# Probabilities turned by VectorE and a DRAM scratch, and weighed one unit later

**Profile.** How to read it: one execution, slowest core, us unless ns; L and a number is a source line. 1 busy time by engine, 2 the same in 40 slices (tenths; PEclk the granted TensorE clock), 3 DMA queues, 4 the chain that set the end, 5 groups by cost and what they waited for, 6 DMA issues and landing times.

```text
span 2156.8 us, 36136 instructions
## 1 busy us (share of the span) xinstructions
PE 2107.0 (98%) x12101; PEld 1846.2 (86%) x12101; DVE 1498.6 (69%) x3145; ACT 1045.5 (48%) x2464; POOL 433.2 (20%) x281
## 2 busy tenths in 40 slices
PE   7999999999999999999999999999999999999998
PEld 7888878888888888888888888888888888888886
DVE  6877876766776666766676666667676667666676
ACT  3555534444545444544544544544445445445443
POOL 2111101110531110111152111111125211111013
PEclk9999999999999999999999999999999999999999
DMA  4022021010320100110131101001112111100101
GB/s 157 36 83 88 19 70 40 29 37 22 122 65 29 39 19 29 39 39 29 44 103 57 39 30 38 24 25 39 39 49 77 32 38 39 39 29 29 47 2 59
DMA packets 123527, 100.84 MB, mean 47 GB/s; under 512 B 4384, under 2 KB 102736, under 8 KB 123472
## 3 DMA queue, kind: packets, MB, share of 16 engines
q1 hardware_dynamic: 118992, 85.50, 12.7%
q0 software_dynamic: 4480, 14.68, 2.0%
HBM read 91.77 MB, written 8.39 MB: 46 GB/s over the span
## 4 chain that ended last, share of the span: by engine, by line
PE 87%; DVE 7%; issue 3%; ACT 2%; DVEq 0%; DMA 0%; ACTq 0%
PE q_ps L312 10%; PE q_ps L314 10%; PE q_ps L313 10%; PE scores_ps L357 6%; PE o_ps L312 5%; PE o_ps L314 5%; PE o_ps L313 5%; PE k_ps L312 5%; PE k_ps L313 5%; PE k_ps L314 5%; PE z_ps L312 3%; PE scores_ps L313 3%; PE scores_ps L312 3%; PE scores_ps L314 3%; PE z_ps L314 3%; PE z_ps L313 3%
## 5 line engine op out<-in xcount | busy, mean ns | idle before, releaser
L577 ACT ACTIVATE probs<-probs,least 128x128 f32<-128x128 f32 (+3 forms) x512 | 281.9, 552 | 189.3 <-DVE least L963 189.3
L312 PE MATMUL q_ps<-wv_hi,xT_hi 128*128 128x256 f32 x1024 | 301.8, 295 | 2.0 <-DVE q_lo L790 1.6
L971 DVE TENSOR_SCALAR probs<-probs,rowinv 128x128 f32<-128x128 f32 (+3 forms) x512 | 294.6, 640 | 4.6
L314 PE MATMUL q_ps<-wv_hi,xT_lo 128*128 128x256 f32 x1024 | 291.1, 284 | 0.0
L313 PE MATMUL q_ps<-wv_lo,xT_hi 128*128 128x256 f32 x1024 | 291.0, 284 | 0.0
L645 POOL TENSOR_TENSOR wo_lo<-raw_o,wo_hi 128x1024 fp32r<-128x1024 f32 x32 | 76.6, 2395 | 947.9 <-ACT wo_hi L513 947.9
L524 ACT ACTIVATE k_first<-k_ps,bias 128x128 f32<-128x128 f32 x128 | 47.0, 367 | 428.8 <-PE k_ps L314 428.8
L645 POOL TENSOR_TENSOR wqk_lo<-raw_qk,wqk_hi 128x1024 fp32r<-128x1024 f32 x64 | 153.9, 2404 | 485.1 <-ACT wqk_hi L505 485.1
L963 DVE CUSTOM_DVE_ANT_0 probs<-scores_ps,mask 128x128 f32<-128x128 f32 (+3 forms) x512 | 219.7, 485 | 5.7 <-issue 5.3
L312 PE MATMUL o_ps<-wo_hi,z_hi 128*128 128x512 f32 x512 | 203.8, 398 | 3.1 <-DVE z_lo L1020 1.7
L312 PE MATMUL k_ps<-xT_hi,wqk_hi 128*128 128x512 f32 x512 | 201.2, 393 | 5.2 <-DVE ffn_wT L896 5.2
(11 more groups left out here) (124 smaller groups left out, 4797.3 us busy)
## 6 DMA issues: line engine op xcount, KB each, us to landing
raw_qk<-in_L_attn_W_Q_dram SPq DMA_DIRECT2D x64, 256.0 KB, 2.8
raw_qk<-in_L_attn_W_K_dram SPq DMA_DIRECT2D x64, 256.0 KB, 3.1
raw_v<-in_L_attn_W_V_dram SPq DMA_DIRECT2D x32, 512.0 KB, 3.6
raw_o<-in_L_attn_W_O_dram SPq DMA_DIRECT2D x32, 512.0 KB, 3.3
xn<-in_L_attn_x_dram SPq DMA_DIRECT2D x8, 1024.0 KB, 7.2
xres<-in_L_attn_x_dram POOLq DMA_DIRECT2D x28, 256.0 KB, 3.1
out_dram<-xres POOLq DMA_DIRECT2D x28, 256.0 KB, 2.3
gate<-in_L_attn_x_dram SPq DMA_DIRECT2D x6, 1024.0 KB, 5.5
```

What stands on the lines that cost most here:

```text
L312: nc.tensor.matmul(ps, left_hi, right_hi, start=first, stop=False, skip_group_check=True)
L314: return nc.tensor.matmul(ps, left_lo, right_hi, start=False, stop=last, skip_group_check=True)
L577: e = nc.scalar.activation(probs[:, cols], probs[:, cols], ACT.Exp, bias=least[:, i:i + 1], scale=-1.0, accum_out=rowsum[:, i:i + 1])
L971: ins = nc.vector.tensor_scalar(probs[:, cols], probs[:, cols], rowinv[:, i:i + 1], None, ALU.mult)
```

**Timings so far.**

- time, median of three runs: 2157.5 us
- profiled execution: its own time: 2158.36 us
- its span: 2156.8 us
- TensorE matmul busy: 2107.0 us (98%)
- VectorE busy: 1498.6 us (69%)
- ScalarE busy: 1045.5 us (48%)
- GpSimd busy: 433.2 us (20%)
- granted TensorE clock, mean: 0.992
- moved by DMA: 100.84 MB, 47 GB/s
- chain that ended last: PE 87%, DVE 7%, issue 3%, ACT 2%

**Reference program.**

```python
xn = layernorm(x)                                   # 8 x 512 x 512
q, k, v = (einsum('bpd,hde->bphe', xn, W) + b for W, b in ((W_Q, b_Q), (W_K, b_K), (W_V, b_V)))
scores = where(causal, einsum('bqhe,bkhe->bhqk', q, k) / sqrt(128), -100000.0)
attn = softmax(scores, axis=-1)
z = einsum('bkhe,bhqk->bqhe', v, attn)
s = einsum('bqhe,hed->bqd', z, W_O) + b_O
g = silu(einsum('bsd,od->bso', fp8(xn), fp8(ffn_weight)) + ffn_bias)
out = x + s * g
```

**Patch.** VectorE turns the probabilities in 32x32 blocks into an SBUF tile `turned`; the tile is stored to a DRAM scratch and loaded back in four transfers that exchange the blocks between the four groups of 32 partitions. ScalarE and VectorE split the loaded tile from SBUF, and `weigh_v` of a unit runs in the next unit. The last unit is still turned by TensorE. The multiplication by the inverse sum stays on VectorE. `raw_o`, `ident_b` and `stats` share memory with other tiles, and the lists of the engines are put in a new order.

```diff
+B = 32
+QB = P // B
+PT_AT = [0, 4, 7, 9]
+PT_BLOCKS = 10
+PT_SPLIT = 9
+PT_PIECES = [(0, 4), (4, PT_SPLIT)]
+TURNS = [(0, 0, 1), (1, 0, 2), (2, 0, 2), (2, 2, 1), (3, 0, 2), (3, 2, 2)]
...
+    turned_rows = nc.dram_tensor("turned_rows", [P, QB * PT_BLOCKS * B], F32).ap()
...
+        turned = sb("turned", [QB, PT_BLOCKS, B])
+        pT_hi, pT_lo = sb("pT_hi", [QB, PT_SPLIT * B], F32R), sb("pT_lo", [QB, PT_SPLIT * B], F32R)
...
+        z_blocks = z_ps[:].rearrange("p (i a c) -> p a i c", a=QB, c=B)
...
+            def turn(n, k):
+                u = held(sp, n * 4 + k)
+                wait_apart(sp, turned_done, u + 1)
+                sp.dma_start(turned_rows, turned[:].rearrange("p a x c -> p (a x c)")).then_inc(turned_stored, 16)
+                wait_apart(sp, turned_stored, u * 16 + 16)
+                for b in range(QB):
+                    rows = turned_rows.rearrange("(a k) (b c) -> k a b c", a=QB, b=QB)[:, :, b, :]
+                    sp.dma_start(turned[b * B:(b + 1) * B].rearrange("p a x c -> p a (x c)"), rows).then_inc(turned_loaded, 16)
...
+                    right_hi, right_lo = (p[:, :, PT_AT[j] * B:PT_AT[j + 1] * B].rearrange("p a (i c) -> p a i c", c=B)
+                                          for p in (pT_hi, pT_lo))
+                    product(z_blocks[:, :, j:, :], v_hi[:, b, j, h * E:(h + 1) * E], v_lo[:, b, j, h * E:(h + 1) * E],
+                            right_hi, right_lo, j == 0, False)
...
+                    if not (first and k == 0):
+                        pe.wait_ge(max_done, u * TT)
                     scores(u)
+                    tile = ffn_tile(n, k - 1, early, twice, last)
+                    if tile is not None:
+                        ffn(tile)
                         project_qk(0, nh, nb)
+                    if h == 1 and not first or k == 3:
+                        out_tiles()
                         project_qk(1, nh, nb)
-                    turn_probs(u)
+                    if not (first and k == 0):
+                        owner, pb, ph = (n, (k - 1) // 2, (k - 1) % 2) if k > 0 else (n - 1, 1, 1)
+                        weigh_v(u - 1, pb, ph, owner * 4 + 2 * pb + 2)
                         project_v(1 if k < 2 else 0, h)
-                    weigh_v(u, b, h, n * 4 + 2 * b + 2)
+                    if h == 0 and not (first and k == 0):
+                        out_tiles()
...
+            def split_turned(u):
+                act.wait_ge(turned_loaded, u * (16 * QB) + 16 * QB)
+                nc.scalar.activation(pT_last[:], turned[:, :, PT_SPLIT, :], ACT.Copy)
+                for c0, c1 in PT_PIECES:
+                    nc.scalar.activation(pT_hi[:, :, c0 * B:c1 * B], turned[:, :, c0:c1, :].rearrange("p a x c -> p a (x c)"),
+                                         ACT.Copy).then_inc(pT_hi_done, 1)
...
+            def turn(u):
+                if not (isinstance(u, int) and u == 0):
+                    dve.wait_ge(pT_lo_done, u * 2)
+                for i, j, count in TURNS:
+                    if j == 0:
+                        dve.wait_ge(scaled, u * TT + i + 1)
+                    keys = probs[:, P_AT[i] + j * P:P_AT[i] + (j + count) * P].rearrange("p (j b c) -> p j b c", b=QB, c=B)
+                    at = [PT_AT[j + m] + i - j - m for m in range(count)]
+                    step = at[1] - at[0] if count == 2 else 1
+                    block = turned[:, :, at[0]:at[0] + (count - 1) * step + 1:step, :].rearrange("p b j c -> p j b c")
+                    ins = nc.vector.transpose(block, keys)
+                ins.then_inc(turned_done, 1)
...
                     dve.wait_ge(exp_done, u + 1)
                     nc.vector.reciprocal(rowinv[:], rowsum[:]).then_inc(inv_done, 1)
                     dve.wait_ge(inv_done, u + 1)
                     for i in range(TT):
                         cols = slice(P_AT[i], P_AT[i] + (i + 1) * P)
+                        nc.vector.tensor_scalar(probs[:, cols], probs[:, cols], rowinv[:, i:i + 1], None, ALU.mult).then_inc(scaled, 1)
+                    if not begin:
+                        rest_turned(u - 1)
                         rest_qk(0, u + 1, next_head)
+                    if early:
+                        beside(n, k, 0)
+                    if more:
+                        turn(u)
+                    if gated is not None:
+                        ffn_gate(gated)
+                    if h == 1 and not first or k == 3:
+                        add_tiles()
                         rest_qk(1, u + 1, next_head)
-                    for piece, (c0, c1) in enumerate(PT_PIECES):
-                        dve.wait_ge(pT_hi_done, u * 2 + piece + 1)
-                        nc.vector.tensor_tensor(pT_lo[:, c0:c1], scores_ps[:, c0:c1],
-                                                pT_hi[:, c0:c1].bitcast(F32), ALU.subtract).then_inc(pT_lo_done, 1)
+                    if not begin:
+                        owner, pb, ph = (n, (k - 1) // 2, (k - 1) % 2) if k > 0 else (n - 1, 1, 1)
+                        rest_z(u - 1, head(owner, ph), pb, ph)
+                    if quantised is not None:
+                        quantise(quantised, range(0, 4))
                         rest_v(1 if k < 2 else 0, h, n * 4 + 3 + k)
+                    if quantised is not None:
+                        quantise(quantised, range(4, 6))
+                    if h == 0 and not begin:
+                        add_tiles()
```

More of the change, by code:

```diff
@@ L103, in attention_gated_ffn @@
         rowinv = sb("rowinv", [TT])
-        pT_hi, pT_lo = sb("pT_hi", [9 * P], F32R), sb("pT_lo", [9 * P], F32R)
-        pT_last, v_last = sb("pT_last", [P]), sb("v_last", [GB, 2 * E])
+        turned = sb("turned", [QB, PT_BLOCKS, B])
+        pT_hi, pT_lo = sb("pT_hi", [QB, PT_SPLIT * B], F32R), sb("pT_lo", [QB, PT_SPLIT * B], F32R)
+        pT_last, v_last = sb("pT_last", [QB, B]), sb("v_last", [GB, 2 * E])
         qk_first = [sb(f"{c}_first", [P]) for c in "qk"]
@@ new lines, in pair @@
+            def pair(n, early=False, next_group=None, last=False):
+                coming = [held(sp, head(n + 1, h)) for h in range(2)]
+                for k in range(4):
+                    if not (last and k == 3):
+                        turn(n, k)
+                    if early and n == 1 and k == 0:
+                        sp.wait_ge(x_turned, GT)
+                        sp.wait_ge(first_peaks, 2)
+                        sp.dma_start(xn[:, 0:FFN_KT, :], ffn_rows).then_inc(ffn_loaded, 16)
+                    if early and n == FFN_PAIR and k == 2:
+                        sp.wait_ge(ffn_quant, 1)
+                        for b in range(GB):
+                            load_x(b, GT + b * TT)
+                    if k == 2 and not last:
+                        wait_apart(sp, wo_lo_done, n + 1)
+                        load_qk(1, coming[1])
+                        if not (isinstance(n, int) and n == PAIRS - 2):
+                            wait_apart(sp, wv_lo_done, n + 2)
+                            load_v(held(sp, head(n + 2, 0)))
+                    if k == 3 and not last:
+                        if not (isinstance(n, int) and n == PAIRS - 2):
+                            wait_apart(sp, wqk_lo_done, n * 2 + 3)
+                            load_qk(0, held(sp, head(n + 2, 0)))
+                        wait_apart(sp, wqk_lo_done, n * 2 + 4)
+                        load_o(coming[0])
+                    if early and k % 2 == 1 and STAT_CHUNKS * n + 2 + k // 2 < CHUNKS:
+                        load_chunk(STAT_CHUNKS * n + 2 + k // 2)
+                    if next_group is not None and k == 3:
+                        sp.wait_ge(x_turned, next_group * GT + GT)
+                        for b in range(GB):
+                            start = TILES - TT if isinstance(next_group, int) else sp.snap(next_group * GT + GT + b * TT)
+                            if b == 1 or not isinstance(next_group, int):
+                                load_x(b, start)
@@ L271, in _ @@
                 sp.dma_start(every[:], bass.AP(row.tensor, row.offset, [[0, P], [1, D]])).then_inc(bcast_loaded, 16)
-            load_o(0)
[L273 to L301, removed]
+            sp.wait_ge(wv_lo_done, 1)
+            load_v(2)
+            sp.wait_ge(wqk_lo_done, 1)
+            load_qk(0, 2)
+            sp.wait_ge(wqk_lo_done, 2)
+            load_o(0)
+            for n in range(FFN_PAIR + 1):
+                pair(n, early=True)
+            with sp.Fori(FFN_PAIR + 1, HP - 1) as n:
+                pair(n)
+            with sp.Fori(0, GROUPS - 2) as group:
+                pair(sp.snap(group * HP + (HP - 1)), next_group=sp.snap(group + 1))
+                with sp.Fori(0, HP - 1) as m:
+                    pair(sp.snap(group * HP + HP + m))
+            pair(PAIRS - 1 - HP, next_group=GROUPS - 1)
+            with sp.Fori(PAIRS - HP, PAIRS - 2) as n:
+                pair(n)
+            pair(PAIRS - 2)
+            pair(PAIRS - 1, last=True)
             for t in range(TT):
```

(119 more changed lines are left out.)

77 lines of the change are left out of this document (30 added, 47 removed).

**After the run.** The kernel now needs 3.2% less time.

The changed kernel takes 2088.7 us (median of four runs, 2087.8 to 2089.4). That is 0.968 of the time of the kernel before, with an interval of 0.966 to 0.970: 69 us faster, where 97 us were forecast.

The account below looks back on a forecast made before the run. TensorE, busy 98% of the span, was taken to bound the kernel. 2157 - 145 = 2012 us, plus about 50 us for waits, gave 2062 us; the forecast was 2060 us, between 2010 and 2135.

Parts of the forecast that it names:

- The gain: On TensorE: taking ten probability transposes off it in each of 127 units gives back about 145 us.
- the hand-over on either side: Around TensorE's transposes: raises their 1.09 us directly on the chain to about 1.2 us a unit.
- VectorE pays 1.7 to 2 us a unit for turning: On VectorE: turning 1280 more columns with six instructions makes it busy 13.6 us of a 15.7 us unit.
- the slow scaling: On VectorE: 512-column scaling averages 1577 ns, three times its neighbours, in stretches where GpSimd runs.
- The loop through the single scratch: Turn, store, issues, load, copies and subtraction through one buffer: about 13.6 us, under a 15.7 us unit.
- The way to the other side: Scratch loop with late VectorE and slower DMA takes 17.2 us a unit, 2200 us in all; slower given 0.17.
- weigh_v waiting for pT_lo in units without output tiles ahead: On TensorE: weigh_v starts just when pT_lo is due; such waits charged 0.4 us a unit, about 50 us.
- VectorE has no slack in these pairs: In heavy pairs (statistics, layernorm of a new group, quantisation), VectorE was said to have no slack.

**Why the prediction was right, and where it was off.**

The main cause of the 69 us is that TensorE's list is shorter by ten transposes a unit, on an engine that set the pace before and still does. Putting ten such transposes, whose result nobody reads, back into each of 127 units of the changed kernel cost 108.7 us, 4.2 us in each ordinary pair of four units. All the rest of the change, without this relief, costs 2197.4 - 2157.8 = 40 us: -108.7 + 40 is the 69 us.

That the forecast of 2060 us came within 29 us of 2088.7 us is in part luck: the change was charged 50 us for a wait that hardly occurs, and costs that were not foreseen came to a similar sum.

- *The gain: 145 us off TensorE, with the hand-over on either side.* The mechanism was right, the size was not. The sum does not fit its own terms: 127 units at the 1.2 us that it names are 152 us, and 145 us are 1.14 us a unit. The chain shows 1.09 us a unit, 138 us in all, and a unit with no wait in it went from 15.85 to 14.77 us, so there was no hand-over to save. This can be saved only where TensorE isn't waiting for another engine; measured in the changed kernel the ten transposes are worth 108.7 us.
- *VectorE pays 1.7 to 2 us a unit for turning.* It pays 1.80 us. Yet its busy time rose by 157 us and not by 228 us: the new order moved the scaling of the probabilities away from GpSimd, which saves 110 us, and the scaling in quantise beside it, which costs 52 us. The prediction had noted the slow scaling (1577 ns; about twice its neighbours' 679 to 815 ns and not three times), but took it as unchanged. And the turning costs little time: with five of the six turning instructions left out the kernel gained only 14 us, most of it in the first four pairs, where VectorE also makes statistics.
- *The loop through the single scratch fits under the unit, with 2 us to spare.* It fits: the store lands in 3.0 us, the loads in 3.3 us, and with a quarter of the data, landing in 2.1 and 1.8 us, there was no gain (2092.0 us). The way to the other side, with this loop setting a unit of 17.2 us, did not come about.
- *50 us, 0.4 us a unit, for weigh_v waiting for pT_lo in units without output tiles ahead.* This step failed, in place and in size. Those waits are 23 us in 14 cases, and none of them is in the 18 ordinary pairs. What came back is 69 us (the 138 us that left TensorE's chain less the 69 us won), and it came mostly elsewhere, as the following shows. A stretch is said to give back the time by which it is longer than before, once 1.09 us for each unit's transposes are taken off:

New-group pairs, the three in which the next two batches are also normalised and turned, gave back 33 us: from 213.5 to 233.0 us. In them TensorE stands idle for 31.8 us (before 7.6 us), and in or right after its long waits its granted clock fell to 1.2 GHz for a while, where it had stayed at 2.4 GHz before. The one in pair 15, before and then after (window, its length, busy PE, PEld, DVE, ACT, POOL, granted clock, DMA):

```profile
1032.31:1103.59 71.28, 68.68 (x406) 59.99 (x405) 54.16 (x109) 35.36 (x83) 24.40 (x21) 1.00 0.17 56
```

```profile
984.98:1066.57 81.59, 67.90 (x366) 58.22 (x365) 60.43 (x132) 35.80 (x83) 24.40 (x21) 0.94 0.45 129
```

Over the three pairs TensorE works for 16.2 us at 1.2 GHz, which costs 8.1 us. So the 33 us are 24 us of more idling and 8 us of fallen clock; the clock was no part of the prediction.

Their first unit lasts 21.5 us in the two that a loop comes back to, and 15.0 us in the one reached straight on. VectorE is idle there without a releaser. The timeline before, and then after:

```profile
1033.33 0.75 DVE L1020 SCALAR_TENSOR_TENSOR z_lo<-z_ps,bias,z_hi 128x512 fp32r<-128x512 f32 x1 [0.39 <-ACT z_hi L626]
1036.77 0.29 DVE L963 CUSTOM_DVE_ANT_0 probs<-scores_ps,mask 128x128 f32<-128x128 f32 x1 [2.68 <-issue]
```

```profile
986.09 0.69 DVE L854 TENSOR_TENSOR v_lo<-q_ps,v_hi 128x512 fp32r<-128x512 f32 x1 [2.09 <-ACT v_hi L569]
991.71 0.29 DVE L1047 CUSTOM_DVE_ANT_0 probs<-scores_ps,mask 128x128 f32<-128x128 f32 x1 [4.92 <-issue]
```

The profile's instruction queue moves 8 KB packets about these stretches (two before, at 1034.6 and 1037.1 us; four after, from 986.9 to 992.0 us; the last of each starts 0.3 us after VectorE went on), so I read it as code being loaded. Before, 2.7 us were hidden, as the unit still took 15.9 us; now 4.9 us are seen, because weigh_v needs the pT_lo that stands in VectorE's list behind these minima: TensorE waits 4.8 us for it, and its granted clock in this unit is 0.92, which costs another 1.7 us. Two such units make 2 x 6.4 = 13 us. No experiment took the code loading away; that a quarter of the traffic left it at 4.5 us speaks against the DMA load as its cause. The Trainium skill ("Runtime: NRT & Kernel Launch", Instruction fetch mechanics) says that a taken branch to a page outside the current window must fetch it before execution goes on; the trace agrees in the place, at the jump back of a loop.

Their fourth unit lasts 25 to 28 us, where it took 18.4 to 18.5 us. TensorE waits there for 6.0, 8.1 and 6.0 us, and its granted clock is 0.93, 0.88 and 0.86. VectorE's timeline of the one in pair 15 shows the queue behind which the adding of the output tiles stands, while TensorE waits 8.1 us for it (last row, TensorE):

```profile
1046.61 3.88 DVE L1059 TENSOR_SCALAR probs<-probs,rowinv 128x128 f32<-128x128 f32 x4
1050.41 2.48 DVE L1012 TENSOR_TENSOR pT_lo<-turned,pT_hi 128x512 fp32r<-128x512 f32 x2
1052.81 0.74 DVE L848 SCALAR_TENSOR_TENSOR q_lo<-q_ps,bias,q_hi 128x512 fp32r<-128x512 f32 x1
1053.47 1.79 DVE L1032 STREAM_TRANSPOSE turned<-probs 128x128 f32<-128x128 f32 x6
1055.20 1.77 DVE L966 SCALAR_TENSOR_TENSOR gate<-quant_m,quant_v 128x512 f32<-128x512 f32 x1
1056.89 1.28 DVE L994 TENSOR_TENSOR acc<-o_ps,acc 128x512 f32<-128x512 f32 x2
...
1058.30 1.96 PE L350 MATMUL o_ps<-ident,xn 128*128 128x128 f32 x8 [8.12 <-DVE acc L994]
```

No single entry explains it: cutting GpSimd's output work took 1 us off two of these units and 3.5 us off the third, leaving out most of the turning took nothing, and adding the tiles sooner left their sum within half a microsecond, as TensorE's shorter waits came with a lower clock. Which of the three lasts 28 us, if any, differs from run to run. That VectorE has no slack in these pairs was foreseen; what each entry of the queue is worth stays open.

The end, from the last unit's scores on, gave back 12 us. With the weighing one unit later, the last unit but one is weighed in a row with the last unit's own work, and the products and sums that VectorE makes ahead for two of the last output tiles stand between the two: 10.3 us of the 12 us lie ahead of the last pT_lo. Putting these sums behind it made the kernel 7.6 us shorter, of which 4.1 us lie in the stretch that this changes; the rest lies where it changes nothing, and its cause stays open. Behind the last z_lo the end is 1.9 us longer, as TensorE's clock is at 1.2 GHz there: a step of the output projection adds 0.43 us to the chain, and 0.24 us at 2.4 GHz. Part of the 12 us may be chance, as the end was 4.8 us shorter with the output tiles of other pairs added sooner. This cost of the delay was not in the prediction at all.

An ordinary pair (no new group, one FFN tile) gave back 0.9 us, over 18 pairs 16 us. Of this, TensorE stands idle for 6.7 us: the FFN's matmuls now come right behind the scores and wait for the quantised tile, 0.37 us a pair. What the other 9 us are is not shown. Three engines in one pair (start, us, engine, line):

```profile
1293.99 2.74 POOL L703 TENSOR_TENSOR wqk_lo<-raw_qk,wqk_hi 128x1024 fp32r<-128x1024 f32 x1 [6.83 <-ACT wqk_hi L543]
...
1294.50 2.51 DVE L979 TENSOR_SCALAR quant_v<-quant_v,inv_xw 128x512 f32<-128x512 f32 x1
...
1299.92 1.04 PE L417 MATMUL k_ps<-ffn_wT,xq 128*128 128x512 bf16 x4 [0.37 <-DVE xq L987]
```

The scaling in quantise has a median of 2.51 us, and had one of 0.49 us before: the new order puts it beside GpSimd's subtraction of the weights. Before, the probabilities' scaling stood there, with a mean of 1577 ns for 512 columns, and TensorE had other work meanwhile. No run took this scaling away from GpSimd, so that it makes the wait of 0.37 us is read from the order and not tested.

The first four pairs, in which VectorE also makes statistics, gave back 10 us; leaving out most of the turning took 8.9 us off them, so there it is mostly VectorE's added work.

The forecast time of 2060 us was 29 us short: the gain 7 us too large (145 for 138), the charge 19 us too small (50 for 69), and the rest rounding. The stops at the loops' jumps, the fallen clock and the end were missing from it.

**What to carry to other kernels.**

When work leaves the engine that sets the pace, price it by its share of the chain, and then look for what comes back not in the average unit but in the exceptions: the first unit behind a loop's jump, the last unit of a pipeline that was made one step longer, the units with extra work. An engine that has to wait can lose more than the wait: here its clock fell after it, and a change that shortened the idling by 5 us made these pairs no faster. Moving a consumer one unit later hides a transfer, but it also moves what stood beside it: look which engine's long operation now lies next to which. Putting the relieved work back as a dummy splits a change into relief and cost with one run. And look where in the profile a gain lies before it is put down to the edit.

**What the runs showed of the hardware.**

VectorE's turning instructions are steady: 285 ns for 128 columns and 402 ns for 256 on average, at most 409 ns over all 762, also beside GpSimd. Its subtraction for pT_lo is not always: with one operand in PSUM it took at most 826 ns before, though 26 of the 256 ran beside GpSimd's work; with both in SBUF two of the 254 take 1.88 us, both beside GpSimd's sum with x, and the longest is 825 ns when GpSimd's work on the output tiles is cut short. So moving an operand from PSUM to SBUF seems to have opened VectorE to GpSimd, on two cases. The Trainium skill ("GPSIMD Engine Reference", Specifications) says that VectorE instructions with two SBUF inputs contend with GpSimd; the trace agrees with 1881 against 825 ns.

VectorE's scaling by a number a partition, 512 columns in SBUF, takes 2.5 to 2.7 us beside GpSimd's weight subtraction: 60 of the 128 that scale the probabilities before, 28 of the 32 in quantise after. The others of these take 0.5 us.

TensorE's granted clock fell to 1.2 GHz in or right after waits of 4.7 to 8.1 us in the new-group pairs (0.92 in the first unit of pair 15, 0.88 in its fourth). In the kernel before, where its longest wait in these pairs was 1.5 us, it stayed at 2.4 GHz throughout them.
